# First batch of a delta-rule attention and mixture-of-experts kernel: weights split in three, beta's tile last, the Gram products in two parts, expert weights loaded at once and their low halves moved from GpSimd to VectorE

## The chip, the cores and the metric

The kernel runs on one core of one Trainium2 chip. The time is the device time of the whole program in microseconds (us); the median of three runs of the kernel before is 611.72 us (610.02 to 615.26). The profile is of one more execution of it, which took 614.59 us; the span between its first and last recorded work is 612.7 us.

## The reference

One layer on x of shape (4, 512, 256), float32. `delta_rule` is a recurrence over 512 tokens; the kernel solves it in chunks of 32 tokens.

```python
q = short_conv_silu(x @ Wq, conv_q)      # causal, 4 taps, then silu; k and v alike
q = l2norm(q); k = l2norm(k)             # per head: 8 heads of 32
beta = jax.nn.sigmoid(x @ Wb)
def step(S, inp):                        # one token
    u = b_[..., None] * (v_ - einsum('bhk,bhkv->bhv', k_, S))
    S = S + einsum('bhk,bhv->bhkv', k_, u)
    o = einsum('bhk,bhkv->bhv', q_, S)
o = o * rsqrt(mean(o * o) + 1e-5) * norm_w
x = layernorm(x + o.reshape(b, t, 256) @ Wo)
probs = softmax(x @ Wr); top 2 of 8 experts, weights renormalised
g = einsum('bsh,ehi->besi', x, Wg); u = einsum('bsh,ehi->besi', x, Wu)   # I = 176
y = einsum('besi,eih->besh', silu(g) * u, Wd)
x = layernorm(x + einsum('bse,besh->bsh', combine, y))
```

## The kernel before

The four sequences of 512 tokens ("batches") are worked on one after the other in a software pipeline: while TensorE (PE) runs the experts of batch b-1 and the solve of batch b, the projections of batch b+1 are made in between. Every engine has its own instruction stream, written by hand in program order; engines are tied only by semaphores, so an instruction that waits holds up all behind it on its engine.

Matrix products in full precision are made of three: each operand is split into a high part (rounded to fp32r) and a low part (the rest), `three()` multiplies high by high, high by low and low by high. So the weights have `w_hi` and `w_lo` (for k, q and v), `wb_hi` and `wb_lo` (beta), `gu_hi` and `gu_lo` (the experts' gate and up weights, 8 experts of 704 columns), and x has `xT_hi` and `xT_lo`.

The first batch has nothing to run beside it. Its path is:

- SyncE's queue loads x, then Wk, Wq, Wv, Wo into `big`, and two experts' Wg and Wu into two halves of `h`. PE transposes x (L354), ScalarE (ACT) copies `xT_hi` (L556), VectorE (DVE) subtracts `xT_lo` (L858). DVE then makes `wb_hi`, `w_hi`, `wb_lo`, `w_lo` (L1257 to L1266), each `w` in one instruction of 1536 columns, and the output and router weights (L1270 to L1273).
- PE waits for the whole split (`split_ok`) and makes seven tiles in the order beta, k0, k1, v0, q0, q1, v1, in three PSUM banks. `take_beta` (L862) transposes the beta tile on DVE. For each k and q tile ACT scales it by the last tap (L561) and DVE adds the three others (`convolve`, L873, three instructions that read the bank); for each v tile ACT makes four products (L561, L567) and GpSimd (POOL) adds them (L735).
- ACT applies silu (L596), DVE transposes to tokens (`to_tokens`, L914), ACT squares (L584, L588), DVE sums (L886) and finds the inverse roots (L809 to L825).
- DVE then makes `kn` (L324), the v half of `R` (L919), `knf` (L927), the k half of `R` (L329), `qn` (L922) and the two halves of `rhs1` (L932, L935). `gram` (L344, 128 products of 32 by 64) waits for all of it. ACT takes the right half of the products, P, out of PSUM (`take_p`, L600), and only then DVE takes the left half, A (`take_a`, L939).
- DVE inverts I + A in 32 by 32 blocks: sizes 2 (L945 to L970), 4 (L250, L989), 8 (L997 to L1012), and, after `xT_lo` of the next batch, 16 (L1023 to L1041), and transposes the result (L1044, `TT_done`), for which the solve on PE waits.

The profile's names drop trailing digits: `right` is `right1`, which holds `rhs1`; `tok` holds `kn`, `qn` and `knf` or P; `x` is `x2`.

Experts' weights: for expert j ACT copies `gu_hi` from the staging half (L672, `high_done`), POOL subtracts `gu_lo` (L764, `stage_free`), and SyncE's queue loads expert j+2 into the freed half (L305). Two experts are done before the mask of P (`mask_p`, L725), six after it, while DVE inverts.

Of the kernel before, what the change touches and what calls it, by code (L numbers as in the profile page):

```python
# [73 lines left out]
def build(nc, x, wq, wk, wv, wb, cq, ck, cv, norm_w, wo, wr, wg, wu, wd, out):  # L74
# [9 lines left out]
    with ctx:  # L84
# [78 lines left out]
        def pieces():  # L163
            for e in range(E):
                yield gu_hi[:, :, e, :], gu_lo[:, :, e, :], (wg[e], wu[e]), KT

        PIECES = list(pieces())
        slots = [h[:, k * KT * 2 * I:(k + 1) * KT * 2 * I] for k in range(2)]

        def slot(j):  # L170
            hi = PIECES[j][0]
            n = hi.shape[1] * hi.shape[2]
            return slots[j % 2][:, 0:n].rearrange("p (t n) -> p t n", t=hi.shape[1])

        def loaded(j):

            return 16 * 2 * (j // 2 + 1)

        BETWEEN = [range(0, 2), range(2, 6), range(6, 8)]
# [15 lines left out]
        def due(table, n):  # L195
# [15 lines left out]
        names = """ld_wd ld_x ld_res ld_small ld_late ld_w ld_slot0 ld_slot1 st_out  # L211
            const_ok split_ok stage_free zero_ok
# [48 lines left out]

        TILES = [None, (0, 0), (0, 1), (2, 0), (1, 0), (1, 1), (2, 1)]
        FREED = [("proj_free", 5, 1), ("proj_free", 5, 2), ("proj_free", 5, 3), ("v_products", HG, 1), ("proj_free", 5, 4)]

        def proj_bank(b, n):

            return pa[:, 1 + (n + 2) % 3, :] if b is FIRST else pg[n % 2][:]
# [10 lines left out]
        def _(sp):  # L278
# [17 lines left out]
            stage = big[:, 0:3 * KT * D].rearrange("p (t w n) -> p t w n", t=KT, w=3)  # L296
            for j, w in enumerate((wk, wq, wv)):
                sp.dma_start(stage[:, :, j, :], w.rearrange("(t p) n -> p t n", p=P)).then_inc(s["ld_w"], 16)
            stage_o = big[:, 1536:1536 + HG * D].rearrange("p (g n) -> p g n", g=HG)
            sp.dma_start(stage_o, wo.rearrange("(g p) n -> p g n", p=P)).then_inc(s["ld_w"], 16)  # L300
            for j, (hi, lo, src, n) in enumerate(PIECES):
                if j >= 2:
                    sp.wait_ge(s["stage_free"], j - 1)
                for half, w in enumerate(src):
                    sp.dma_start(slot(j)[:, :, half * I:(half + 1) * I], w.rearrange("(t p) n -> p t n", p=P)).then_inc(s[f"ld_slot{j % 2}"], 16)  # L305
                if j == 1:
# [26 lines left out]
        def _(pe):  # L333
# [23 lines left out]
            def projection(b, n):  # L357
# [5 lines left out]
                if n >= held:  # L363
                    name, per_batch, count = FREED[n - held]
                    pe.wait_ge(s[name], per_batch * b + count)
# [1009 lines left out]
```

## Time and profile before

| | |
|---|---|
| device time, median of 3 runs | 611.72 us (610.02 to 615.26) |
| device time of the profiled execution | 614.59 us |
| its span | 612.7 us |
| busy, PE / PE weight load | 438.1 / 385.8 us |
| busy, DVE / ACT / POOL | 398.8 / 213.8 / 54.8 us |
| first batch's x loaded | 4.9 us |
| first projection starts | 11.88 us |
| Gram products start | 47.84 us |
| A taken from PSUM | 55.51 us |
| inverse ready (`TT_done`), solve starts | 94.13, 94.28 us |

Of the span, the first 94 us hold only work of the first batch; from there PE, DVE and ACT work on two or three batches at once. A row of the timeline gives the start, the time until the last of its instructions ends, the engine, the line, the operation, output<-inputs with their shapes, the count, and in brackets the idle time of that engine just before it with what ended it. SPq and ACTq are the queues' issues of transfers. Rows of the windows view give the busy time of each engine, the granted clock of PE (1.00 is full speed), and the share and rate of the transfer engines. PE's products in float32 have two records each, so 128 products are 256 records.

### The profile page before, as it was taken

How to read it: one execution, taken by the hardware profiler on the slowest of the kernel's cores; microseconds unless marked ns; L12 is line 12 of the kernel's file. 1: busy time of each engine (PE TensorE's matmuls, PEld its weight loads, DVE VectorE, ACT ScalarE, POOL GpSimd, SP SyncE). 2: the span in 40 equal slices, each digit the busy share in tenths (PEclk: the TensorE clock that was granted, in tenths of full speed). 3: DMA queues.
4: the chain of work that ended last, by engine and by line, in shares of the span. 5: the costliest groups of instructions: out<-in, count | busy, mean ns of one | idle time of the engine just before them, and what ended most of it. 6: DMA issues, size and time to landing. Idle time of an engine off the chain costs nothing.

```text
span 612.7 us, 17183 instructions
## 1 busy us (share of the span) xinstructions
PE 438.1 (71%) x7672; PEld 385.8 (63%) x7672; DVE 398.8 (65%) x892; ACT 213.8 (35%) x486; POOL 54.8 (9%) x52
## 2 busy tenths in 40 slices
PE   3505008724539796999879787899697987879994
PEld 2405007614439685778779666788696866779993
DVE  4694993686885837768878677868687332763223
ACT  1622202540024327424244255232342421334441
POOL 2403600220100004001000022010000000000000
PEclk9956558955857998789969896899798989979997
DMA  5032300010000000200000101000001000001001
GB/s 152 0 106 56 111 0 3 3 50 24 2 0 0 2 4 2 60 14 2 2 0 1 37 4 37 2 3 2 0 1 52 22 3 4 0 1 35 1 1 35
DMA packets 14825, 12.79 MB, mean 21 GB/s; under 512 B 2080, under 2 KB 14752, under 8 KB 14752
## 3 DMA queue, kind: packets, MB, share of 16 engines
q1 hardware_dynamic: 13200, 11.67, 6.2%
q8 instruction: 60, 0.98, 0.7%
q10 hardware_dynamic: 1552, 0.03, 0.1%
q14 instruction: 13, 0.11, 0.1%
HBM read 9.60 MB, written 2.10 MB: 19 GB/s over the span
## 4 chain that ended last, share of the span: by engine, by line
PE 52%; DVE 35%; ACT 6%; issue 5%; DMA 1%; DVEq 0%; ACTq 0%
PE pa L344 14%; PE py L500 10%; PE pg L336 8%; PE pg L337 6%; PE pg L338 6%; DVE big L255 3%; PE ph L490 3%; DVE y L873 2%; DVE tok L914 2%; DVE h L1241 2%; PE pa L465 2%; DVE systems L1041 1%; DVE flipped L1044 1%; ACT v_prods L567 1%; DVE systems L1091 1%
## 5 line engine op out<-in xcount | busy, mean ns | idle before, releaser
L336 PE MATMUL pg<-gu_hi,x2T_hi 128*128 128x352 f32 x256 | 101.1, 395 | 13.6 <-ACT uc L652 8.7
L337 PE MATMUL pg<-gu_lo,x2T_hi 128*128 128x352 f32 x256 | 89.5, 350 | 0.0
L338 PE MATMUL pg<-gu_hi,x2T_lo 128*128 128x352 f32 x256 | 89.2, 348 | 0.0
L649 ACT ACTIVATE sg<-pg 128x176 f32<-128x176 f32 x128 | 40.5, 316 | 136.1 <-PE pg L338 136.1
L500 PE MATMUL py<-wd_all,hT 128*128 128x256 f32 x352 | 87.1, 392 | 0.0
L1241 DVE TENSOR_TENSOR h<-sg,uc 128x352 f32<-128x352 f32 x64 | 35.2, 553 | 65.4 <-ACT uc L652 65.4
L500 PEld LDWEIGHTS py<-wd_all,hT 128*128 128x128 f32 x352 | 67.9, 199 | 8.2 <-issue 0.2
L336 PEld LDWEIGHTS pg<-gu_hi,x2T_hi 128*128 128x128 f32 x256 | 53.6, 209 | 17.5 <-ACT uc L652 9.7
L344 PE MATMUL pa<-R,flipped 32*32 32x64 f32 x1024 | 21.9, 258 | 47.9 <-DVE flipped L1044 47.9
L337 PEld LDWEIGHTS pg<-gu_lo,x2T_hi 128*128 128x128 f32 x256 | 54.0, 211 | 0.6
L338 PEld LDWEIGHTS pg<-gu_hi,x2T_lo 128*128 128x128 f32 x256 | 53.8, 210 | 0.0
L652 ACT ACTIVATE uc<-pg,cw 128x176 f32<-128x176 f32 x128 | 51.4, 402 | 6.4 <-DVE cw L1229 6.4
L344 PEld LDWEIGHTS pa<-R,flipped 32*32 32x32 f32 x1024 | 20.6, 135 | 50.5 <-issue 50.5
L735 POOL TENSOR_TENSOR y<-y,v_prods 128x511 f32<-128x511 f32 (+2 forms) x24 | 27.6, 1148 | 216.2 <-ACT v_prods L567 214.9
L344 PE MATMUL pa<-systems,zb 32*32 32x32 f32 x896 | 21.0, 216 | 34.2 <-DVE systems L1091 27.2
L873 DVE SCALAR_TENSOR_TENSOR y<-pg,taps,y 128x511 f32<-128x511 f32 (+2 forms) x36 | 27.0, 749 | 24.2 <-ACT y L561 23.4
L344 PEld LDWEIGHTS pa<-systems,zb 32*32 32x32 f32 x896 | 14.4, 122 | 44.9 <-DVE systems L1091 31.0
L344 PE MATMUL pa<-right,tok 32*32 32x64 f32 x1024 | 21.8, 249 | 25.3 <-DVE right L935 22.6
L344 PEld LDWEIGHTS pa<-right,tok 32*32 32x32 f32 x1024 | 19.8, 129 | 27.6 <-issue 27.6
L344 PEld LDWEIGHTS pa<-R,tok 32*32 32x32 f32 x2048 | 29.9, 105 | 7.6 <-issue 7.6
L660 ACT ACTIVATE hT<-ph 128x512 f32<-128x512 f32 (+1 forms) x48 | 27.0, 563 | 21.0 <-PE ph L490 21.0
L344 PE MATMUL pa<-R,tok 32*32 32x64 f32 x2048 | 33.4, 215 | 1.3 <-issue 1.1
(191 smaller groups left out, 763.7 us busy)
## 6 DMA issues: line engine op xcount, KB each, us to landing
y<-in_L_attn_hidden_states SPq DMA_DIRECT2D x8, 512.0 KB, 3.9
out_x<-x SPq DMA_DIRECT2D x4, 512.0 KB, 3.0
h<-in_L_ffn_Wg SPq DMA_DIRECT2D x8, 176.0 KB, 2.5
h<-in_L_ffn_Wu SPq DMA_DIRECT2D x8, 176.0 KB, 2.7
wd_all<-in_L_ffn_Wd SPq DMA_DIRECT2D x1, 1408.0 KB, 7.9
big<-in_L_attn_Wk SPq DMA_DIRECT2D x1, 256.0 KB, 4.4
big<-in_L_attn_Wq SPq DMA_DIRECT2D x1, 256.0 KB, 4.7
big<-in_L_attn_Wv SPq DMA_DIRECT2D x1, 256.0 KB, 5.0
```

Source lines behind the costliest of these rows:

```text
L255: return eng.tensor_tensor(out4, left.unsqueeze(2).broadcast_to(k4), right.unsqueeze(1).broadcast_to(k4), ALU.mult)
L336: pe.matmul(dst, a_hi, b_hi, start=first, stop=False)
L337: pe.matmul(dst, a_hi, b_lo, start=False, stop=False)
L338: return pe.matmul(dst, a_lo, b_hi, start=False, stop=last)
L344: ins = pe.matmul(dst[rows], left[rows, g * C:g * C + C], right[rows], start=True, stop=True)
L500: last = pe.matmul(py[:, 0:D], hT[:, at, f - f0, :], wd_all[:, f, :], start=f == 0, stop=f == FT - 1)
L649: act.activation(sg[:, n % HELD, :], pg[e % 2][:, 0:I], ACT.Silu)
L652: act.activation(uc[:, n % HELD, :], pg[e % 2][:, I:2 * I], ACT.Copy, scale=cw[:, m % 2, t, e:e + 1]).then_inc(s["gated"], 1)
L660: act.activation(hT[:, k % 2, 0:f1 - f0, :], ph[:, 0:(f1 - f0) * P].rearrange("p (f n) -> p f n", n=P), ACT.Copy).then_inc(s["hT_done"], 1)
L735: pool.tensor_tensor(at, at, v_product(b, hg, shift)[:, 0:T - shift], ALU.add).then_inc(s["v_added"], 1)
L873: ins = dve.scalar_tensor_tensor(at, proj_bank(b, TILES.index((j, hg)))[:, 0:T - shift], taps[:, j, hg, TAPS - 1 - shift:TAPS - shift], at ...
L1241: dve.tensor_tensor(h[:, (e - 1) * I:(e + 1) * I], g2, u2, ALU.mult).then_inc(s["h_done"], 1)
```

## The change

On SyncE's queue Wk, Wv and Wq (in this order, a semaphore each) are followed by Wo and all sixteen loads of the experts' Wg and Wu, which go to eight staging places in `h`, `sg`, `uc` and `x2` with no wait; x of the second batch and Wd come behind them. ACT makes `w_hi` in three instructions, DVE `w_lo` in three; PE's tiles come as k0, v0, k1, q0, v1, q1, beta. DVE's beta split stands ahead of `xT_lo`. On DVE the v half of `R` and the output and router weights come behind `rhs1`. The Gram products run in two parts, first those with the k half of `rhs1` (A), then, after A is taken, those with the q half (P); `knf` of the first batch lies in `x_top_prod`. ACT copies `gu_hi` of all eight experts after `x_split(1)`, DVE subtracts `gu_lo` of five experts before `take_beta(1)` and three after it, and GpSimd has no part in it. From the second batch on nothing else differs.

```diff
+        FIRST_ORDER = [1, 3, 2, 4, 6, 5, 0]
+        FIRST_FREED = [("proj_free", 1), ("v_products", 1), ("proj_free", 2), ("proj_free", 3)]
...
-            for j, w in enumerate((wk, wq, wv)):
-                sp.dma_start(stage[:, :, j, :], w.rearrange("(t p) n -> p t n", p=P)).then_inc(s["ld_w"], 16)
+            for j, w, name in ((0, wk, "ld_wk"), (2, wv, "ld_wv"), (1, wq, "ld_wq")):
+                sp.dma_start(stage[:, :, j, :], w.rearrange("(t p) n -> p t n", p=P)).then_inc(s[name], 16)
...
-            for j, (hi, lo, src, n) in enumerate(PIECES):
-                if j >= 2:
-                    sp.wait_ge(s["stage_free"], j - 1)
-                for half, w in enumerate(src):
-                    sp.dma_start(slot(j)[:, :, half * I:(half + 1) * I], w.rearrange("(t p) n -> p t n", p=P)).then_inc(s[f"ld_slot{j % 2}"], 16)
+            for e in range(E):
+                for half, w in enumerate((wg[e], wu[e])):
+                    sp.dma_start(stages[e][:, :, half * I:(half + 1) * I], w.rearrange("(t p) n -> p t n", p=P)).then_inc(s["ld_gu"], 16)
...
             def projection(b, n):
-                if n == 0:
+                if n == (1 if b is FIRST else 0):
                     pe.wait_ge(s["xT_lo_done"], KT * (b + 1))
...
+                if b is FIRST:
+                    at = FIRST_ORDER.index(n)
+                    pe.wait_ge(s["w_split"], 1 if n in (1, 2) else 2 if n == 3 else 3)
+                    if at >= 3:
+                        name, count = FIRST_FREED[at - 3]
+                        pe.wait_ge(s[name], count)
...
+            def first_gram():
+                pe.wait_ge(s["proj_free"], 5)
+                pe.wait_ge(s["v_products"], HG)
+                pe.wait_ge(s["knf_done"], 1)
+                for part in range(2):
+                    pe.wait_ge(s["rhs1_done"], part + 1)
+                    if part:
+                        pe.wait_ge(s["A_done"], 1)
+                    n = slice(part * C, (part + 1) * C)
+                    for g in range(G):
+                        last = by_head(pa64[:, g, n], knf_of(0), g, rhs1[:, g, n])
+                    last.then_inc(s["mm1_done"], 1)
...
             def take_p(b):
-                act.wait_ge(s["mm1_done"], b + 1)
+                if b is FIRST:
+                    act.wait_ge(s["Rv_done"], 1)
+                act.wait_ge(s["mm1_done"], b + 2)
...
-                if step is None:
-                    high_parts(1)
-                    high_parts(2)
+                if b is FIRST:
+                    act.wait_ge(s["ld_gu"], 16 * 2 * E)
+                    for e in range(E):
+                        act.activation(gu_hi[:, :, e, :], stages[e], ACT.Copy).then_inc(s["high_done"], 1)
...
+            for j, name in ((0, "ld_wk"), (2, "ld_wv"), (1, "ld_wq")):
+                act.wait_ge(s[name], 16)
+                act.activation(w_hi[:, :, j, :], stage[:, :, j, :], ACT.Copy).then_inc(s["w_high"], 1)
...
-            taps_and_silu(0)
+            for n in FIRST_ORDER[:-1]:
+                tap(0, *TILES[n])
+            silu(0, 0)
+            silu(0, 1)
+            tanh_beta(0)
             silu(0, 2)
...
             def take_a(b):
-                dve.wait_ge(s["pt_done"], b + 1)
+                if b is FIRST:
+                    dve.wait_ge(s["mm1_done"], 1)
+                else:
+                    dve.wait_ge(s["pt_done"], b + 1)
...
+                if b is FIRST:
+                    low_parts(range(0, 5))
                 between(0)
+                if b is FIRST:
+                    low_parts(range(5, E)).then_inc(s["split_ok"], 1)
                 between(1)
...
+            x_split(0)
+            for n, j in enumerate((0, 2, 1)):
+                dve.wait_ge(s["w_high"], n + 1)
+                dve.tensor_tensor(w_lo[:, :, j, :], stage[:, :, j, :], wide(w_hi[:, :, j, :]), ALU.subtract).then_inc(s["w_split"], 1)
...
+            def low_parts(experts_of):
+                for e in experts_of:
+                    dve.wait_ge(s["high_done"], e + 1)
+                    last = dve.tensor_tensor(gu_lo[:, :, e, :], stages[e], wide(gu_hi[:, :, e, :]), ALU.subtract)
+                return last
...
             normalise_k(dve, 0)
+            scale_k(dve, 0)
+            k_to_channels(0)
+            to_channels(0, 0)
+            normalise_q(0)
+            to_channels(0, 1)
             normalise_v(0)
-            k_to_channels(0)
-            scale_k(dve, 0)
-            normalise_q(0)
-            to_channels(0, 0)
-            to_channels(0, 1)
+            output_weights()
             dve.wait_ge(s["zero_ok"], 1)
             take_a(0)
```

On VectorE, the start of the program stands so before the change (its instructions up to the first convolution, `wb_wide` lies in `systems`, the loaded weights in `big`, the router's in `zb`):

```order
L858 TENSOR_TENSOR xT_lo<-pa,xT_hi 128x512 x2
L1257 COPY systems<-zb 128x2x4 x2
L1260 CAST wb_hi<-systems 128x256
L1263 CAST w_hi<-big 128x1536
L1265 TENSOR_TENSOR wb_lo<-systems,wb_hi 128x256
L1266 TENSOR_TENSOR w_lo<-big,w_hi 128x1536
L1270 CAST wr_parts<-zb 128x2x8
L1271 TENSOR_SCALAR wo_all<-big,norm_col 128x512
L1273 TENSOR_TENSOR wr_parts<-zb,wr_parts 128x2x8
```

and so after it:

```order
L1259 COPY systems<-zb 128x2x4 x2
L1262 CAST wb_hi<-systems 128x256
L1264 TENSOR_TENSOR wb_lo<-systems,wb_hi 128x256
L853 TENSOR_TENSOR xT_lo<-pa,xT_hi 128x512 x2
L1268 TENSOR_TENSOR w_lo<-big,w_hi 128x2x256 x3
```

The beta weights moved ahead of `xT_lo`, the high part left the engine, and three rows moved down to where the next rows show them.

On VectorE, from the normalised k to the start of the inversion, before the change:

```order
L324 TENSOR_TENSOR tok<-tok,rs 128x1024
L919 TENSOR_TENSOR R<-tok,v_beta 128x32x32
L927 STREAM_TRANSPOSE tok<-tok 128x1024
L329 TENSOR_TENSOR R<-tok,nbeta 128x32x32
L922 TENSOR_TENSOR tok<-tok,rs 128x1024
L932 STREAM_TRANSPOSE right<-R 128x32x32
L935 STREAM_TRANSPOSE right<-tok 128x32x32
L939 STREAM_TRANSPOSE systems<-pa 128x1024
L945 COPY systems<-systems 128x16
```

and after it:

```order
L319 TENSOR_TENSOR tok<-tok,rs 128x1024
L324 TENSOR_TENSOR R<-tok,nbeta 128x32x32
L923 STREAM_TRANSPOSE x_top_prod<-tok 128x1024
L928 STREAM_TRANSPOSE right<-R 128x32x32
L917 TENSOR_TENSOR tok<-tok,rs 128x1024
L931 STREAM_TRANSPOSE right<-tok 128x32x32
L914 TENSOR_TENSOR R<-tok,v_beta 128x32x32
L1273 CAST wr_parts<-zb 128x2x8
L1274 TENSOR_SCALAR wo_all<-big,norm_col 128x512
L1276 TENSOR_TENSOR wr_parts<-zb,wr_parts 128x2x8
L938 STREAM_TRANSPOSE systems<-pa 128x1024
L944 COPY systems<-systems 128x16
```

The first Gram part needs the first four of these rows, where the Gram products needed the first seven before; the row of `R` for v and the three rows of output and router weights now stand between `rhs1` and the taking of A.

On VectorE, behind the inverse of the first batch, the rows after the change (before it L862 follows L1044 at once, and L873 follows that):

```order
L1043 STREAM_TRANSPOSE flipped<-systems 128x32x32
L1281 TENSOR_TENSOR gu_lo<-h,gu_hi 128x2x352 x2
L1281 TENSOR_TENSOR gu_lo<-sg,gu_hi 128x2x352 x2
L1281 TENSOR_TENSOR gu_lo<-uc,gu_hi 128x2x352
L857 STREAM_TRANSPOSE btr<-pg 128x512
L1281 TENSOR_TENSOR gu_lo<-uc,gu_hi 128x2x352
L1281 TENSOR_TENSOR gu_lo<-x,gu_hi 128x2x352 x2
L868 SCALAR_TENSOR_TENSOR y<-pg,taps,y 128x511
```

Eight subtractions came to this place, where none stood.

## Rows read from the trace of the kernel before

**Rows 1.** The chain that ended last, from the page: shares of the span
```profile
PE 52%; DVE 35%; ACT 6%; issue 5%; DMA 1%; DVEq 0%; ACTq 0%
```

**Rows 2.** Timeline, VectorE, up to A: start, time, engine, line, names, idle before
```profile
9.73 0.43 DVE L1265 TENSOR_TENSOR wb_lo<-systems,wb_hi 128x256 fp32r<-128x256 f32 x1
10.07 1.75 DVE L1266 TENSOR_TENSOR w_lo<-big,w_hi 128x1536 fp32r<-128x1536 f32 x1
11.74 0.17 DVE L1270 CAST wr_parts<-zb 128x16 fp32r<-128x16 f32 x1
...
14.92 0.72 DVE L862 STREAM_TRANSPOSE btr<-pa 128x512 f32<-128x512 f32 x1 [2.18 <-PE pa L338]
...
17.57 4.54 DVE L873 SCALAR_TENSOR_TENSOR y<-pa,taps,y 128x511 f32<-128x511 f32 x6 [1.93 <-ACT y L561]
...
30.08 3.63 DVE L914 STREAM_TRANSPOSE tok<-y 128x1024 f32<-128x1024 f32 x3 [2.68 <-ACT y L596]
...
39.52 1.22 DVE L324 TENSOR_TENSOR tok<-tok,rs 128x1024 f32<-128x1024 f32 x1
...
55.51 1.25 DVE L939 STREAM_TRANSPOSE systems<-pa 128x1024 f32<-128x1024 f32 x1 [7.82 <-ACT tok L600]
```

**Rows 3.** Timeline, TensorE and ScalarE in the same stretch
```profile
11.88 0.80 PE L336 MATMUL pa<-xT_hi,wb_hi 128*128 128x512 f32 x1 [4.89 <-DVE w_lo L1266]
...
20.24 1.83 ACT L567 ACTIVATE v_prods<-pa,taps 128x512 f32<-128x512 f32 x3
...
47.84 6.48 PE L344 MATMUL pa<-right,tok 32*32 32x64 f32 x256 [22.61 <-DVE right L935]
```

**Rows 4.** Transfers issued in the first 20 us: size, us from issue to landing
```profile
taps<-in_L_attn_conv_v ACTq DMA_DIRECT2D x1, 4.0 KB, 5.6
```

**Rows 5.** Timeline, first batch's inversion up to size 8, with GpSimd's mask
```profile
56.79 1.08 DVE L945 COPY systems<-systems 128x16 f32<-128x16 f32 x1
57.91 3.91 DVE L961 TENSOR_TENSOR big<-systems 128x32 f32<-128x32 f32 x2
...
59.42 2.35 POOL L725 TENSOR_TENSOR tok<-tok,causal 128x1024 f32<-128x1024 f32 x1
...
75.61 1.28 DVE L1012 TENSOR_REDUCE systems<-big 128x64 f32<-128x512 f32 x2
```

**Rows 6.** Timeline, VectorE, the same lines in the second and third batch
```profile
161.09 0.31 DVE L961 TENSOR_TENSOR big<-systems 128x32 f32<-128x32 f32 x2
...
164.64 0.60 DVE L989 TENSOR_REDUCE systems<-big 128x16 f32<-128x64 f32 x4
...
301.02 0.26 DVE L997 COPY XT<-systems 128x128 f32<-128x128 f32 x1
...
302.68 1.29 DVE L1190 TENSOR_TENSOR x2T_lo<-pa,x2T_hi 128x512 fp32r<-128x512 f32 x2
...
306.52 1.28 DVE L1012 TENSOR_REDUCE systems<-big 128x64 f32<-128x512 f32 x2
```

**Rows 7.** Line L945 in all four batches: duration ns, least, median, most
```profile
L945 DVE COPY systems<-systems x4: 169/626/1143, 56.8 to 413.2; 128x16 f32<-128x16 f32 x4
```

**Rows 8.** Timeline, TensorE, products of 32 by 32 in the outputs
```profile
144.55 2.20 PE L344 MATMUL pa<-systems,flipped 32*32 32x32 f32 x146 [0.91 <-DVE systems L1091]
```

**Rows 9.** Windows: stretch, busy times (PE, PEld, DVE, ACT, POOL), PE's granted clock, transfers
```profile
41.00:48.00 7.00, 0.16 (x8) 0.20 (x12) 6.66 (x6) 0.00 (x0) 0.00 (x0) 0.50 0.83 276
144.00:148.00 4.00, 2.20 (x146) 2.10 (x147) 1.09 (x3) 0.00 (x0) 0.00 (x0) 0.50 0.02 4
...
200.00:613.00 413.00, 349.70 (x5691) 310.37 (x5689) 254.69 (x614) 155.62 (x387) 18.49 (x14) 0.91 0.04 12
```

**Rows 10.** Timeline, VectorE, from the end of the inverse into the solve
```profile
92.22 1.91 DVE L1044 STREAM_TRANSPOSE flipped<-systems 128x1024 f32<-128x1024 f32 x1
99.56 0.72 DVE L862 STREAM_TRANSPOSE btr<-pg 128x512 f32<-128x512 f32 x1 [5.43 <-PE pg L338]
103.79 2.32 DVE L873 SCALAR_TENSOR_TENSOR y<-pg,taps,y 128x511 f32<-128x511 f32 x3 [3.51 <-ACT y L561]
```

More of the change, by code:

```diff
@@ L160, in build @@
         wb_wide = A[:, 0:KT * P].rearrange("p (k n) -> p k n", k=KT)
[L163 to L179, printed above, removed]
+        stage = big[:, 0:3 * KT * D].rearrange("p (t w n) -> p t w n", t=KT, w=3)
+        stage_o = big[:, 1536:1536 + HG * D].rearrange("p (g n) -> p g n", g=HG)
+        room = [h, sg, uc, x2]
+        stages = []
+        for buffer, count in zip(room, (2, 2, 2, 2)):
+            flat = buffer[:] if len(buffer.shape) == 2 else buffer[:].rearrange("p a b -> p (a b)") if len(buffer.shape) == 3 else buffer[:].rearrange("p a b c -> p (a b c)")
+            stages += [flat[:, j * KT * 2 * I:(j + 1) * KT * 2 * I].rearrange("p (t n) -> p t n", t=KT) for j in range(count)]
         def earlier(b, k):
@@ L381, in gram @@
                 for g in range(G):
-                    if b is not FIRST and g >= G // 2 and g % 8 == 0:
+                    if g >= G // 2 and g % 8 == 0:
                         pe.wait_ge(s["otok_done"], HG * (b - 1) + g // 8 - 1)
-                    last = by_head(pa64[:, g, :], knf, g, rhs1[:, g, :])
+                    last = by_head(pa64[:, g, :], knf_of(b), g, rhs1[:, g, :])
                     if g == G // 2 - 1 and step:
@@ L538, in _ @@
             x_transposes(0)
-            pe.wait_ge(s["split_ok"], 1)
-            for n in range(7):
+            for n in FIRST_ORDER:
                 projection(0, n)
-            gram(0)
+            first_gram()
             body(0, True, None)
@@ L667, in _ @@
                 act.dma_start(taps[:, j, :, :], w.rearrange("(g p) n -> p g n", p=P)).then_inc(s["ld_small"], 16)
-            def high_parts(part):
-                for j in BETWEEN[part]:
-                    act.wait_ge(s[f"ld_slot{j % 2}"], loaded(j))
-                    act.activation(PIECES[j][0], slot(j), ACT.Copy).then_inc(s["high_done"], 1)
             def body(b, prepares, step):
@@ L1313, in body @@
                 route(b)
-                if step is None:
-                    dve.wait_ge(s["stage_free"], len(PIECES))
-                    dve.tensor_copy(v_all[:], ss[:, 0:1]).then_inc(s["split_ok"], 1)
                 steps(lambda n: experts(b, n), 0, EARLY)
@@ L1321, in _ @@
             dve.memset(ss[:], 1.0).then_inc(k0, 1)
-            dve.wait_ge(k0, 4)
-            take_beta(0)
+            dve.wait_ge(k0, 3)
             for part in range(2 * HG * (TAPS - 1)):
                 convolve(0, part)
+            take_beta(0)
+            for j in range(2):
+                to_tokens(0, j)
             betas(0)
-            for j in range(3):
-                to_tokens(0, j)
+            to_tokens(0, 2)
             for j in range(2):
```

87 lines of the change are left out of this document (33 added, 54 removed).

## The prediction, made before the changed kernel was timed

> **What bounds the kernel now.** I read the page's chain first, then the windows by stage, then the timeline of the first 94 us, since the diff touches nothing later. The chain is PE 52% and DVE 35% [rows 1]. Those are two regimes: from 200 us on PE is busy 349.7 of 413 us [rows 9], while up to 94 us DVE sets the pace alone. The reader is to see in the timeline that DVE is behind every step there: PE waits 4.89 us for `w_lo` and 22.61 us for `rhs1` [rows 3], DVE waits 2.68 us for the silu and 7.82 us for the Gram products and the copy of P [rows 2], and then it works without a pause until the inverse is there at 92.22 + 1.91 = 94.13 us [rows 10]. The solve and all that follows it start from that moment and are not touched. So a microsecond gained on this path should be a microsecond of the whole, and the sum is a new time for two marks: A taken (55.51 us) and inverse ready (94.13 us).
>
> **The change part by part.**
>
> *Start of the projections.* DVE now waits for the small loads before it does anything. The last of them is issued near 2.4 and takes 5.6 us, so it is there at 8.0 [rows 4]. The four beta instructions (two tiny copies, a cast and a subtraction of 0.43) end about 1.0 later, at 9.0; `xT_lo` (two of 512 columns) ends near 10.3, and `w_lo` of k at a third of 1.75 plus a start, 0.7, near 10.95 [rows 2]. ScalarE's high parts take about 0.6 each from 7.6 us and are ahead of that. PE starts at 11.0 instead of 11.88, with k0.
>
> *Projections to tokens.* The first tile, six products, took from 11.88 to 14.9, when DVE picked it up [rows 2, 3]; so k0 is in PSUM at 13.9 to 14.0. ACT scales it by 14.7, DVE convolves 14.7 to 17.0; the six convolutions of the old row take 4.54, so a tile takes 2.27 [rows 2]. Then the new order costs: ACT spends 2.3 us on v0 (0.6 and three products in 1.83 [rows 3]), so k1 is scaled at 19.0 and DVE stands idle for 2 us. k1 is convolved by 21.3, q0 by 23.6. q1 needs k1's bank: PE 21.3 to 23.0, ACT to 23.7, DVE to 26.1, and beta's transpose to 26.8. Before, the last convolution ended at 27.2, but DVE then waited to 30.08 for ACT, whose last v products and table load stood in the way. Now ACT loads the table at 23.7, silu of k is done at 26.1, q at 27.1, tanh 27.4, v (GpSimd's sums end near 26.3) at 28.4. DVE transposes 26.7 to 30.5 with the betas between. From the end of the third transpose (33.71 before) to `kn` the old trace takes 39.52 - 33.71 = 5.8 [rows 2]. So `kn` starts at 36.35 instead of 39.52: **3.2 us**.
>
> *Gram in two parts.* Four DVE instructions at a pitch of about 1.2 instead of seven stand before PE: it starts at 41.3 instead of 47.84. Part one is 128 products of 32 columns. Their price is not in the old Gram row (256 records of 64 columns in 6.48, 25.3 ns each [rows 3]), but the outputs are of this shape: 146 records in 2.20, 15.1 ns each, at the same clock of 0.50 [rows 8, 9]. So 256 records take 3.85 and end at 45.3. Beside them DVE does `qn`, the second `rhs1` and v's `R` (to 44.7), and the output and router weights, 0.8 us from 11.74 to 12.52 [rows 2], to 45.5. A is taken at 45.5 instead of 55.51: with the 3.2 above this is **10.0 us**. The two arrive together, so either being late costs at once; the upper bound is 25.3 ns a record for part one, 6.5 us, which makes A 2.4 us later, the lower one nothing. I take 15.1 since shape and clock are the same.
>
> The Trainium skill has a rule against this step: in "TensorE: Matmul & The Clock Gate", Part 1, start to start never falls below about 25 ns however narrow a product is. By that, 256 records would take 6.4 us and A would be taken at about 47.8. The outputs' row, 15.1 ns a record, disagrees, as four head blocks run side by side.
>
> *Part two and P.* It waits for A (46.75), runs 3.85 to 50.85, ACT copies P by 51.9, GpSimd masks it 51.95 to 54.3, x of the second batch is transposed in time for `xT_lo`. None of this is waited for by DVE but through the mask.
>
> *Inversion without GpSimd.* From L945 to the end of size 8 the first batch takes 75.61 + 1.28 - 56.79 = 20.1 us [rows 5]. The same lines in later batches take 4.15 (L961 to L989) and 6.78 less 1.2 of a foreign pair in between (L997 to L1012), together 9.8 with a gap, and L945 0.17 at its fastest: 10.0 in all [rows 6, 7]. The excess of 10.1 us lies where GpSimd is at work: L961 twice takes 3.91 instead of 0.31 and ends at 61.82, when the mask ends at 59.42 + 2.35 = 61.77 [rows 5, 6]. GpSimd's eight subtractions go, the mask stays. By 51.95 DVE has reached L255 of size 8, a product of two SBUF tensors; its second one then stands until the mask ends, 2.1 us. So size 8 ends at 46.8 + 10.0 + 2.1 = 58.9. The bounds of the mask's cost are 0 (it falls on reductions) and 2.35. `xT_lo` (1.2) and size 16, unchanged with its 16.05, end at 76.1 instead of 94.13. **8.0 us** more, 18.0 in all.
>
> *Low parts on DVE.* Eight at 704 columns; from 0.43 for 256 and 1.75 for 1536 columns [rows 2] about 0.82 each, 6.6 in all. Five (4.1) stand where DVE idled 5.43 us for beta's tile, three (2.5) where it idled 3.51 us [rows 10]. I cost them at nothing; without that cover they cost up to 6.6. ACT's eight high parts (about 0.75 each) follow `x_split(1)` and end near 61, long before. GpSimd's next sums come some 10 us after the last low part. No other wait is new: the 4.35 MB up to the sixteenth load are done near 17 us even at the 276 GB/s of a later load [rows 9], and x of the second batch, behind them in SyncE's queue, still waits for `rs_done` (36 us) and is needed at 52.
>
> *Sum.* 612.7 - 18.0 = 594.7 us of span, 596.6 of device time against the profiled 614.59. The profiled execution was 2.9 us above the median of the three, so against that median I expect 611.7 - 18.0 = 593.7.
>
> **The rivals.**
>
> - *Part one is not cheaper than half* (25 ns a record). For it: its weight loads are as many as before. Against: the outputs' row. Then 596. Chance 0.08.
> - *GpSimd was not what stretched DVE*, the first pass through these lines is slow of itself. For it: only first-batch rows are long. Against: L945 is again slow in a later batch (up to 1143 ns, 169 at its fastest [rows 7]), where only a mask runs. Then only 10.0 is gained: 601.7. Chance 0.05.
> - *The small loads come late.* Twelve more loads of 176 KB follow the first four on SyncE's queue; if the small ones had to share until the bulk is through, they would be there near 15 us, DVE would hold `xT_lo` and everything behind it for 7 us: 600.7. Against: the last one landed 5.6 us after its issue with bulk loads queued before and behind it [rows 4]. Chance 0.05. The Trainium skill, in "DMA: Bandwidth & Descriptors", Queues, rings and completion order, has each DMA engine take turns between queue rows, packet by packet; by this rule the small loads on ACT's row would not wait for SyncE's bulk.
> - *The low parts push the solve.* If they cost all their 6.6 us: 600.3. It decides above 5.43 + 3.51 us. Chance 0.06.
> - *PE's clock, slower than before.* The experts' stages get 0.91 of the clock [rows 9]. With the first 94 us denser the granted clock there might fall. To lose 18 us and 6 more, PE's 52% of the chain, 319 us, must grow by 7.5%: 0.91 to 0.85. At 0.88 it only eats half of the gain. Against it: from the solve on the order of all engines is the same, so PE's pauses are too. Then 618 or more. Chance 0.02.
>
> **How the numbers follow.** My forecast, within 589.5 to 597.5, has 0.74, and the rivals as above. The lower end is the mask's cost gone (2.1) and a median 2 us lower as the three runs scatter; the upper end of the range takes in the rivals at 600 to 601. Likeliest 593.7, range 589.5 to 601. One per cent, 6.1 us, is about what a measurement of this kernel can tell from no change: faster by more than that takes all cases but the clock's and mixtures of two rivals, 0.95; within it 0.03; slower 0.02.
>
> **What would show it.** In the changed profile: first projection at 11.0; `kn` at 36.4; first Gram part 41.3 to 45.3 and A taken at 45.5; L960 twice in 0.3 us; one stall of some 2 us beside the mask; inverse ready at 76.1; DVE idle about 1 us before beta's transpose even with five low parts ahead of it; and every mark from the solve on 18 us earlier. It would be wrong if `w_lo` of k came after 12 us, if DVE waited for part one, if L250 or L255 were still long with GpSimd idle, or if later marks moved by less than the inverse did.

## The result, and the profile after

The changed kernel takes 587.69 us (median of 4 runs, 586.47 to 590.17) against 612.75 us of the kernel before, run beside it (4 runs, 610.02 to 615.26): a ratio of 0.9618 with a 95% interval of 0.957 to 0.9666, so 25.1 us gained where 18.0 were forecast. As a ratio the forecast was 0.9706 (593.7 to 611.7). A run over 1.5% above the fastest of its kernel, as 593.54 and 592.75 below, counts in the medians given here and not in the ratios. The profiled execution took 590.17 us, its span 588.4 us, 24.3 less than the span before.

The chain that ended last, from the page of the kernel after, answers to [rows 1]:

```profile
PE 56%; DVE 32%; issue 6%; ACT 5%; DMA 1%; ACTq 0%; DVEq 0%
```

VectorE has lost share and TensorE gained it: 35% of 612.7 us are 214, 32% of 588.4 are 188. The timeline of the kernel after, VectorE, answers to [rows 2, 5, 10]:

```profile
7.54 0.25 DVE L1259 COPY systems<-zb 128x8 f32<-128x8 f32 x2 [2.74 <-DMA taps<-in_L_attn_conv_v]
...
9.68 1.88 DVE L1268 TENSOR_TENSOR w_lo<-big,w_hi 128x512 fp32r<-128x512 f32 x3
...
35.32 1.22 DVE L319 TENSOR_TENSOR tok<-tok,rs 128x1024 f32<-128x1024 f32 x1
...
46.65 1.25 DVE L938 STREAM_TRANSPOSE systems<-pa 128x1024 f32<-128x1024 f32 x1 [2.51 <-PE pa L339]
...
48.15 0.31 DVE L960 TENSOR_TENSOR big<-systems 128x32 f32<-128x32 f32 x2
...
55.27 2.93 DVE L245 TENSOR_TENSOR big<-systems,Y 128x512 f32<-128x512 f32 x2
...
74.86 1.91 DVE L1043 STREAM_TRANSPOSE flipped<-systems 128x1024 f32<-128x1024 f32 x1
...
79.79 0.88 DVE L1281 TENSOR_TENSOR gu_lo<-uc,gu_hi 128x704 fp32r<-128x704 f32 x1
...
82.95 0.72 DVE L857 STREAM_TRANSPOSE btr<-pg 128x512 f32<-128x512 f32 x1 [2.27 <-PE pg L333]
...
87.18 2.32 DVE L868 SCALAR_TENSOR_TENSOR y<-pg,taps,y 128x511 f32<-128x511 f32 x3 [1.14 <-ACT y L570]
```

`kn` starts at 35.32 (forecast 36.35), A is taken at 46.65 (45.5), L960 is back at 0.31 for its two, the inverse is ready at 74.86 + 1.91 = 76.77 (76.1). These marks came out within 1.2 us, and up to the inverse 17.4 us are gained where 18.0 were forecast. So the 7 us beyond the forecast lie later, where the prediction had said that nothing changes. TensorE and GpSimd in the timeline of the kernel after, up to the first inverse, answer to [rows 3, 5]:

```profile
10.51 0.76 PE L331 MATMUL pa<-xT_hi,w_hi 128*128 128x512 f32 x1 [3.46 <-DVE w_lo L1268]
...
40.23 2.47 PE L339 MATMUL pa<-right,x_top_prod 32*32 32x32 f32 x169 [15.75 <-DVE right L928]
...
44.71 1.39 PE L339 MATMUL pa<-right,x_top_prod 32*32 32x32 f32 x87 [2.01 <-issue]
```
```profile
54.71 2.35 POOL L731 TENSOR_TENSOR tok<-tok,causal 128x1024 f32<-128x1024 f32 x1 [28.81 <-ACT tok L604]
```

Both executions are cut by marks that each has: A taken (L939 before, L938 after), the inverse's transpose (L1044, L1043), A of the second batch, the routing weights `cw` of the first batch (L1229, L1232), and the second inverse's transpose.

| us | to A | A to inverse | inverse to second A | to `cw` | `cw` to second inverse | to the end |
|---|---|---|---|---|---|---|
| before | 55.51 | 36.71 | 66.41 | 25.10 | 28.15 | 400.8 |
| after | 46.65 | 28.21 | 67.92 | 25.12 | 22.97 | 397.5 |
| gain | 8.9 | 8.5 | -1.5 | 0 | 5.2 | 3.3 |

Up to `cw` the gain has even fallen, to 15.8 us. The surprise stands in the fifth column. TensorE in the timeline of the kernel before, at the end of the first batch's router products and at its first expert product:

```profile
178.82 0.35 PE L481 MATMUL pa<-wr_parts,x2T_lo 128*128 128x8 f32 x1
184.04 0.66 PE L336 MATMUL pg<-gu_hi,x2T_hi 128*128 128x352 f32 x1 [4.87 <-DVE v_all L1317]
```

The same place in the kernel after:

```profile
162.99 0.35 PE L491 MATMUL pa<-wr_parts,x2T_lo 128*128 128x8 f32 x1
163.20 0.64 PE L331 MATMUL pg<-gu_hi,x2T_hi 128*128 128x352 f32 x1
```

Before, TensorE stood 4.87 us between router and experts; after, it goes straight on. What it stood for is VectorE's copy to `v_all`. In the timeline of the kernel before it is the first instruction behind the routing:

```profile
183.73 0.19 DVE L1229 TENSOR_TENSOR cw<-routing 128x32 f32<-128x32 f32 x1
183.84 0.14 DVE L1317 COPY v_all<-ss 128x1 f32<-128x1 f32 x1
```

The copy takes 0.14 us and computes nothing that is used: it carries the third signal of `split_ok`, which says that GpSimd's low parts are all there. The old code waited for that behind `route(0)`, so TensorE also waited for the whole routing. The changed code signals behind the last low part, some 80 us earlier. Of this, the diff shown with the change has only the new signal; these lines of it go with that:

```diff
-                    pe.wait_ge(s["split_ok"], 3)
+                    pe.wait_ge(s["split_ok"], 2)
...
-                    dve.wait_ge(s["stage_free"], len(PIECES))
-                    dve.tensor_copy(v_all[:], ss[:, 0:1]).then_inc(s["split_ok"], 1)
```

The granted clock (third number from the end) in the windows of the kernel before, the 7 us behind the wait:

```profile
183.70:187.00 3.30, 2.96 (x10) 2.96 (x11) 0.26 (x2) 0.61 (x2) 0.00 (x0) 0.50 0.00 0
187.00:191.00 4.00, 4.00 (x20) 3.93 (x19) 1.91 (x3) 1.91 (x5) 0.00 (x0) 0.61 0.00 0
```

and in the kernel after, from its `cw` on:

```profile
167.90:171.20 3.30, 2.94 (x19) 2.62 (x18) 1.97 (x4) 2.78 (x9) 0.00 (x0) 1.00 0.00 0
```

TensorE was at the lower of its two levels behind the old wait, and at the upper one after `cw` in the kernel after, where it had by then run expert products for 4.7 us.

### The profile page after: what moved, and what is told of

Same layout as the page of the kernel before. It is cut to its first block, busy times and chain, and to the rows that moved or that the text cites. A ratio compares the mean times of both kernels' runs of the same rounds, so it can differ in the third digit from the quotient of the medians.

```text
span 588.4 us, 17705 instructions
## 1 busy us (share of the span) xinstructions
PE 437.2 (74%) x7928; PEld 384.3 (65%) x7928; DVE 395.6 (67%) x900; ACT 214.9 (37%) x489; POOL 41.1 (7%) x44
## 4 chain that ended last, share of the span: by engine, by line
PE 56%; DVE 32%; issue 6%; ACT 5%; DMA 1%; ACTq 0%; DVEq 0%
PE pa L339 16%; PE py L510 10%; PE pg L331 9%; PE pg L333 7%; PE pg L332 7%; DVE big L245 3%; PE ph L500 3%; DVE tok L909 2%; PE pa L475 2%; DVE h L1244 2%; DVE systems L1040 1%; DVE flipped L1043 1%; ACT v_prods L576 1%; DVE systems L1094 1%; DVE ss L881 1%
## 5 line engine op out<-in xcount | busy, mean ns | idle before, releaser
L331 PE MATMUL pg<-gu_hi,x2T_hi 128*128 128x352 f32 x256 | 99.6, 389 | 10.8 <-ACT uc L656 10.8
L332 PE MATMUL pg<-gu_lo,x2T_hi 128*128 128x352 f32 x256 | 88.3, 345 | 0.0
L500 PE MATMUL ph<-ident,h 128*128 128x128 f32 x176 | 27.2, 273 | 4.0 <-ACT hT L664 3.0
L617 ACT ACTIVATE R<-pa 128x512 f32<-128x512 f32 x16 | 9.6, 598 | 48.6 <-PE pa L339 48.6
```

The source lines that it names most:

```text
L331: pe.matmul(dst, a_hi, b_hi, start=first, stop=False)
L332: pe.matmul(dst, a_hi, b_lo, start=False, stop=False)
L500: last = pe.transpose(ph[:, (f - f0) * P:(f - f0 + 1) * P], h[:, f * P:(f + 1) * P], ident[:])
```

## The experiments

The theory (A) is that this removed wait is worth some 5 us; the rival (B) is that the 7 us come from something else, such as the granted clock's luck in later stages or the scatter of single executions, and the signal's place is worth nothing. Other runs undo the parts of the change one by one.

### The late signal put back, and the early one alone

In the changed kernel, the copy and its signal again behind the routing:

```diff
                 route(b)
+                if b is FIRST:
+                    dve.tensor_copy(v_all[:], ss[:, 0:1]).then_inc(s["split_ok"], 1)
...
-                    pe.wait_ge(s["split_ok"], 2)
+                    pe.wait_ge(s["split_ok"], 3)
```

> The changed kernel with the last signal for the first experts given where it was before the change: VectorE gives it behind the routing of batch 0 (one small copy), and TensorE waits for three signals instead of two. Nothing else changes. Theory A (the 7 us beyond the forecast came mainly from this wait, which the change removed: TensorE stood 4.9 us behind the routing, then ran its first experts at the granted clock 0.50): about 5 us slower than the changed kernel, 592 to 594 us, with an idle time of about 5 us on TensorE ahead of its first expert product, and the second batch's inverse ready 5 us later. Theory B (the surplus is the granted clock's luck in later stages): within 1.5 us of the changed kernel, 587 to 589.

In the kernel before, the signal without VectorE: TensorE waits for GpSimd's own semaphore.

```diff
-                    pe.wait_ge(s["split_ok"], 3)
+                    pe.wait_ge(s["stage_free"], len(PIECES))
...
-                if step is None:
-                    dve.wait_ge(s["stage_free"], len(PIECES))
-                    dve.tensor_copy(v_all[:], ss[:, 0:1]).then_inc(s["split_ok"], 1)
```

> The kernel before, with one edit: TensorE's first experts wait for GpSimd's eighth low part itself instead of for VectorE's copy behind the routing; the copy and its wait are gone. Theory A: 5 us faster than the kernel before, about 607 to 608 us, all of it between the routing of batch 0 (183.7 us) and the second batch's inverse. Theory B: within 1.5 us of the kernel before.

With the late signal the changed kernel takes 594.1 us (591.93 to 598.5), 0.9718 of the kernel before (0.9653 to 0.9783); against the changed kernel's 0.9618 that is 1.0% or 6.1 us slower (the two intervals just touch; against the 0.9595 of the changed kernel's second set of runs, below, they lie apart). Its waits, from 154 to 176 us, and its window from 170 us:

```profile
PE pg L331 <- DVE v_all L1325: 4.9, 1, 4.9
```
```profile
170.00:174.00 4.00, 3.51 (x12) 3.51 (x13) 0.40 (x3) 0.61 (x2) 0.00 (x0) 0.51 0.00 0
```

The wait is back with 4.9 us, the clock behind it is 0.51, and from `cw` to the second inverse it takes 26.89 instead of 22.97. The kernel before with the early signal takes 605.75 us (602.93 to 607.4), 0.9894 (0.9837 to 0.9952). Its window behind `cw`:

```profile
183.00:187.00 4.00, 3.60 (x24) 3.29 (x23) 2.33 (x6) 3.00 (x9) 0.00 (x0) 1.00 0.00 0
```

From `cw` to the second inverse: 22.96, against 28.15 in the first profile of the kernel before and 26.82 in the second. Removing the wait gives 5.7 us (611.46 to 605.75; 3 to 10 by the interval) without the rest of the change; putting it back takes 3.9 us in its own stretch with the rest there. Theory A holds for 4 to 6 us; of B scatter is left, as the next runs show. The late-signal kernel's profile also shows a scatter of its own at the start: its small loads came late, VectorE's first copy is at 8.73, the first projection at 11.71, and A at 48.66. These 2.0 us belong to that one execution; what part of them is in the 6.1 us between medians isn't known.

### Both kernels once more

> The changed kernel once more, unchanged, for its scatter. If the surplus over the forecast is the wait removed behind the routing, its marks repeat: A to inverse 28.2 us, routing to the second batch's inverse 23.0 us, first projection between 10.4 and 11.8 as the small loads land; 586 to 590 us. If luck of the granted clock had part in it, the stretch from the second inverse to the end (397.5 us in its first profile, 400.8 in that of the kernel before) comes out 2 us or more longer.

> The kernel before, once more, for a second profile of it. Expected: A taken at 55.4 to 55.6, the first inverse begun at 92.0 to 92.3, routing to the second batch's inverse 28.1 us, and from the second inverse to the end between 395 and 401 us, as the granted clock falls.

The changed kernel: 590.18 us (588.25 to 592.49, 6 runs), 0.9595 (0.9553 to 0.9636) against 614.37 beside it (11 runs). This median lies inside the range of the forecast (589.5 to 601), but both ratios, 0.9618 and 0.9595, lie below the forecast's 0.9706 with their whole intervals. A at 47.20, A to inverse 28.22, `cw` to second inverse 22.97: the same as in its first profile. The kernel before, once more: 613.63 us in one run, A at 56.02, then 38.31, and 26.82. The last column of the table does not repeat. From the second inverse to the end the profiles that keep the old start took 400.8, 397.8 and 394.6, the nine others 395.8 to 400.0; the means are 397.7 and 397.5. The 3.3 us in it are scatter. Roughly, the length goes with TensorE's granted clock over this stretch: 0.89 or 0.90 in the three profiles that took over 399 us, 0.91 in the two under 396.

### GpSimd takes the low parts again

In the changed kernel, the eight subtractions behind the mask on GpSimd and none on VectorE:

```diff
                 mask_p(b)
+                if b is FIRST:
+                    for e in range(E):
+                        pool.wait_ge(s["high_done"], e + 1)
+                        last = pool.tensor_tensor(gu_lo[:, :, e, :], stages[e], wide(gu_hi[:, :, e, :]), ALU.subtract)
+                    last.then_inc(s["split_ok"], 1)
...
-                    low_parts(range(0, 5))
-                    low_parts(range(5, E)).then_inc(s["split_ok"], 1)
```

VectorE also waits for them before it writes over `x2`, where one of the staging places lies.

> The changed kernel with the eight low parts of the expert weights back on GpSimd, behind the mask, all weights loaded at once as in the changed kernel; VectorE waits for them before it writes x2. They then run from about 58 to 72 us, beside the inversion. Forecast's theory (a VectorE instruction with two SBUF inputs stands while GpSimd works on SBUF): VectorE's copies and products between 58 and 72 us stretch, its reductions and its reads of PSUM do not, and the inverse is ready 5 to 8 us later; 592 to 596 us. Rival (the first pass was slow of itself or because of the loads): the inverse at 76.8 us as in the changed kernel, the time the same or 0.5 us less.

It takes 595.5 us (594.63 to 597.68), 0.9741 (0.9678 to 0.9805). From A to the inverse 34.28 instead of 28.21: of the 8.5 us which this stretch gave, 6.1 are gone. Its timeline beside GpSimd's work (the second row of GpSimd is the second instruction of the first row's pair):

```profile
60.54 1.28 DVE L858 TENSOR_TENSOR xT_lo<-pa,xT_hi 128x512 fp32r<-128x512 f32 x2
62.45 5.49 POOL L771 TENSOR_TENSOR gu_lo<-sg,gu_hi 128x704 fp32r<-128x704 f32 x2
64.23 3.71 POOL L771 TENSOR_TENSOR gu_lo<-sg,gu_hi 128x704 fp32r<-128x704 f32 x1
62.76 3.65 DVE L245 TENSOR_TENSOR big<-systems,XT 128x2048 f32<-128x2048 f32 x1
66.34 2.68 DVE L245 TENSOR_TENSOR x_top_prod<-systems,XT 128x1024 f32<-128x1024 f32 x1
69.05 2.29 DVE L1034 TENSOR_REDUCE Y<-big 128x128 f32<-128x2048 f32 x1
```

The kernel after, the product and the reduction of the same size:

```profile
61.04 2.29 DVE L245 TENSOR_TENSOR big<-systems,XT 128x2048 f32<-128x2048 f32 x1
64.50 2.29 DVE L1029 TENSOR_REDUCE Y<-big 128x128 f32<-128x2048 f32 x1
```

The product of two tensors in SBUF is stretched from 2.29 to 3.65 us; the reduction, with one input, keeps its 2.29, and the pair of subtractions that read PSUM its 1.28. (One copy within SBUF, L1027, is stretched too, from 0.37 to 0.99.) GpSimd's first pair, beside VectorE's last size-8 reductions and its reads of PSUM, takes 3.32 us, the others, which meet products, 4.3 to 5.5. So both engines lose, above all where VectorE's operands both come from SBUF. The Trainium skill, in "SBUF — State Buffer", Who interferes with whom, says that the two engines share one pair of ports, which the one that comes first holds for its whole instruction. The trace agrees. GpSimd's instruction from 62.45 to 64.26 was under way when VectorE's product began at 62.76; the product ends at 66.41, 2.15 us behind it, where it takes 2.29 alone. GpSimd's next one, from 64.23, ends at 67.94, 1.53 us behind the product, where one alone takes 1.66. So each stood nearly until the other's instruction was over. The mask does the same in the kernel after: it ends at 57.06, and the pair of products from 55.27 ends at 58.20, 1.14 us behind it, where the pair takes 1.29 alone.

### One Gram part instead of two

```diff
-                for part in range(2):
-                    pe.wait_ge(s["rhs1_done"], part + 1)
-                    if part:
-                        pe.wait_ge(s["A_done"], 1)
-                    n = slice(part * C, (part + 1) * C)
-                    for g in range(G):
-                        last = by_head(pa64[:, g, n], knf_of(0), g, rhs1[:, g, n])
-                    last.then_inc(s["mm1_done"], 1)
+                pe.wait_ge(s["rhs1_done"], 2)
+                for g in range(G):
+                    last = by_head(pa64[:, g, :], knf_of(0), g, rhs1[:, g, :])
+                last.then_inc(s["mm1_done"], 2)
...
 # take_p: ScalarE copies P behind A
+                    act.wait_ge(s["A_done"], 1)
```

> The changed kernel with the Gram products of the first batch in one part of 64 columns again, started when both halves of rhs1 are there; A is taken first, then P. Forecast's theory (the split saves the late start and halves the products): TensorE starts about 2.3 us later than in the changed kernel, takes 6.5 us without a pause, A is taken 2.3 to 2.6 us later and the inverse is ready by as much later, less up to 1.65 us if the mask falls elsewhere: 589 to 590.5 us. Rival (the pauses of 2.0 and 1.5 us inside the two parts, put down to issue, come with narrow products and eat what the split gives): A taken less than 1 us later, and the kernel within 1 us of the changed one.

It takes 595.79 us (590.98 to 597.05), 0.9677 (0.9628 to 0.9726). Its timeline:

```profile
43.55 5.36 PE L339 MATMUL pa<-right,x_top_prod 32*32 32x64 f32 x256 [18.15 <-DVE right L928]
...
49.44 1.25 DVE L935 STREAM_TRANSPOSE systems<-pa 128x1024 f32<-128x1024 f32 x1 [4.37 <-PE pa L339]
```

From `kn` to A it takes 13.19 (36.25 to 49.44) instead of 11.33 (35.32 to 46.65): the split is worth 1.9 us. The records of 64 columns cost 5.36 / 256 = 20.9 ns and run without a pause, while the narrow ones cost 2.47 / 169 = 14.6 ns and then stop for 2.01 us. The 20.9 mix two clocks, as the windows of this run show (the first number behind the last bracket is the granted clock):

```profile
43.55:45.50 1.95, 1.95 (x76) 1.95 (x80) 1.52 (x4) 0.00 (x0) 0.00 (x0) 0.50 0.09 24
45.50:47.50 2.00, 2.00 (x109) 1.95 (x101) 0.00 (x0) 0.00 (x0) 0.00 (x0) 0.74 0.00 0
47.50:48.90 1.40, 1.40 (x89) 1.24 (x86) 0.00 (x0) 0.00 (x0) 0.00 (x0) 1.00 0.04 12
```

That is 25.7 ns a record at 0.50 and 15.7 at 1.00. In the kernel after, the clock stays at 0.50 from 40 to 54 us, over both narrow parts and their pauses; in the kernel before, the wide products took 6.48 us, at 0.50 up to 52.0 us. The split gains 1.50 us on the products (5.36 against 2.47 + 1.39) and starts them 2.39 earlier behind `kn` (4.91 against 7.30), and loses 2.01 in the pause: 1.88 in all. Against the 6.48 us of the kernel before it would be 1.1 more. By its median this kernel is 5.6 us slower than the changed one, timed beside it; its marks up to the first inverse explain 2.5 of that (49.44 and 28.50 against 47.20 and 28.22), and the rest stays open.

### The beta weights behind `w_lo`, and the mask late

The first moves VectorE's wait for the small loads and the four beta instructions behind the three `w_lo`; ScalarE's first tile then waits for the small loads itself:

```diff
-            dve.wait_ge(s["ld_small"], 16 * 4)
-            # the four beta instructions
             x_split(0)
             for n, j in enumerate((0, 2, 1)):
                 dve.wait_ge(s["w_high"], n + 1)
                 dve.tensor_tensor(w_lo[:, :, j, :], stage[:, :, j, :], wide(w_hi[:, :, j, :]), ALU.subtract).then_inc(s["w_split"], 1)
+            dve.wait_ge(s["ld_small"], 16 * 4)
+            # the four beta instructions
```

> The changed kernel with VectorE's wait for the small loads and the four beta instructions behind w_lo instead of ahead of xT_lo; ScalarE waits for the small loads ahead of its first tap. In three profiles the first projection started at 10.51, 10.74 and 11.71 us, as the last small load landed at 7.5, 7.8 and 8.7. Theory (that load sets the start of the whole chain, and its landing differs from run to run): first projection near 9.1 us in any run, the beta instructions lie in VectorE's idle 2.6 us ahead of the first convolution, and A and the inverse are 1.4 to 2.5 us earlier: 585.5 to 586.5 us. Rival (ScalarE's high parts or the loads of the weights are next, within 0.5 us): gain under 0.5 us.

The second holds GpSimd's mask of the first batch back until VectorE has done the first five low parts:

```diff
             def mask_p(b):
+                if b is FIRST:
+                    pool.wait_ge(s["stage_free"], 1)
...
-                    low_parts(range(0, 5))
+                    low_parts(range(0, 5)).then_inc(s["stage_free"], 1)
```

> The changed kernel with GpSimd's mask of P of the first batch held until VectorE has made the fifth low part, that is into VectorE's idle 2.3 us ahead of the beta transpose of the second batch. Theory (the mask stretches the second pair of size-8 products from 1.29 to 2.93 us and nothing else): that pair takes 1.29 again, the inverse is ready 1.6 us earlier after A is taken (26.6 instead of 28.2 us), and the kernel 1.0 to 1.6 us faster. Rival (the mask now stretches a low part or comes late for the P products): the 1.6 us come back by the outputs of batch 0.

> The changed kernel with both edits together: the beta weights behind w_lo, and the mask of P held until the fifth low part. Theory: the two are independent, the first ahead of A and the second behind it, so the gains add up: the inverse is ready 3 us earlier than in the changed kernel, 583.5 to 585.5 us, faster than both kernels. Rival: with an earlier A the first batch waits elsewhere (loads of the second x, high parts on ScalarE), and less than 2 us are left.

The first edit: 586.34 us (583.96 to 593.54), 0.9524 (0.9476 to 0.9573), against 590.18 of the changed kernel beside it. Its timeline:

```profile
9.72 0.76 PE L331 MATMUL pa<-xT_hi,w_hi 128*128 128x512 f32 x1 [2.10 <-DVE w_lo L1262]
...
10.70 0.24 DVE L1265 COPY systems<-zb 128x8 f32<-128x8 f32 x2
```

The projections start 0.8 us earlier and `kn` 0.45 (34.87). But A is taken at 46.46 and the inverse's transpose starts at 74.95, against 46.65 and 74.86 in the first profile of the changed kernel and 47.20 and 75.42 in the second. The 1.4 to 2.5 us that were expected at these marks did not come, and the 3.8 us between the medians are more than the marks explain; the intervals of the two ratios touch. The start no longer hangs on a transfer of 4 KB, whose landing put VectorE's first copy anywhere from 7.40 to 8.73 us in the kernels which wait for it there.

The second edit: 586.94 us (582.14 to 589.31), 0.9537 (0.9486 to 0.9588). Its timeline, the pair that stood beside the mask, and the mask where it is now:

```profile
55.76 1.29 DVE L245 TENSOR_TENSOR big<-systems,Y 128x512 f32<-128x512 f32 x2
...
79.60 2.38 POOL L733 TENSOR_TENSOR tok<-tok,causal 128x1024 f32<-128x1024 f32 x1 [53.65 <-DVE gu_lo L1283]
...
81.33 0.72 DVE L859 STREAM_TRANSPOSE btr<-pg 128x512 f32<-128x512 f32 x1 [1.81 <-PE pg L333]
```

The pair takes 1.29 instead of 2.93, and A to inverse is 26.58 instead of 28.21: the stall was worth 1.6 us, as expected. The median is 3.2 us below that of the changed kernel, again more than the marks explain. The mask now lies where VectorE is idle anyway for 1.81 of its 2.38 us.

Both together: 586.32 us (583.12 to 592.75, 6 runs), 0.9555 (0.9507 to 0.9602), against 0.9595 and 0.9618 of the changed kernel in its two sets of runs. In the marks the gains add: the inverse's transpose starts at 73.08 instead of 75.42, where the edits alone gave 74.95 and 73.71. These 2.3 us (1.8 against the first profile) are less than the 3 that were expected, and the time misses its 583.5 to 585.5. In the time the kernel can't be told from either edit alone, and its interval overlaps that of the changed kernel. By its marks up to the inverse it is the best version, by its time less than one per cent ahead.

### One split of the weights instead of three

The projections wait for the third `w_split` at once:

```diff
-                    pe.wait_ge(s["w_split"], 1 if n in (1, 2) else 2 if n == 3 else 3)
+                    pe.wait_ge(s["w_split"], 3)
```

> The changed kernel, where TensorE's first projection waits for the whole split of the q, k and v weights (all three thirds) instead of for k's alone. Expected from the changed kernel's row (three thirds in 1.88 us): the first projection starts 1.2 us later after xT_lo, and kn by the same; A is taken 1.2 us later. If the chain is bound by ScalarE's taps of v instead, kn is less than 0.5 us later.

One run, 591.26 us. Its timeline:

```profile
8.17 0.25 DVE L1259 COPY systems<-zb 128x8 f32<-128x8 f32 x2 [3.38 <-DMA taps<-in_L_attn_conv_v]
...
12.35 0.76 PE L331 MATMUL pa<-xT_hi,w_hi 128*128 128x512 f32 x1 [4.67 <-DVE w_lo L1268]
```

From VectorE's first copy to the first projection 4.18 us instead of 2.97: the split by three is worth 1.2 us at the start, two thirds of `w_lo`. From the first copy to `kn` it takes 29.45 us (37.62 less 8.17), where the six other profiles with the same start took 27.8 to 28.7, so at least 0.8 of it arrives there. The one time of a whole run can't show so little.

## Why the prediction was wrong

The forecast was 593.7 us with a range from 589.5; 587.69 lies below it. The direction was right, and so was the mechanism at the start, with 17.4 of 18.0 us up to the inverse. The size was not, as a second mechanism was missed. That the median fell outside the range by 1.8 us owes something to scatter too: the second set of runs gave 590.18.

- **The step that failed**: "The solve and all that follows it start from that moment and are not touched", and with it "since the diff touches nothing later". The diff does touch something later: the wait for `split_ok` at TensorE's first experts, and the copy behind the routing that gave it. That copy takes 0.14 us, and the prediction put what hangs on it at nothing, with no row for it. The change took away a stall of 4.87 us at 179 to 184 us and a stretch at clock 0.50 behind it. Measured: 5.2 us between the marks (3.9 in the second profile of the kernel before), 5.7 us alone in the kernel before, 3.9 us when put back. 18.0 + 5.2 would have given 588.5 for the median, 0.8 above what was measured; that it comes so near is partly luck, as other misses cancel (see the sum below).
- **Start of the projections**: forecast 11.0, measured 10.51, and 9.53 to 12.35 over the later kernels. The mechanism holds (PE starts behind `w_lo` of k, `w_lo` behind the small loads).
- **Projections to tokens**: 35.32 against 36.35, gain 4.2 instead of 3.2. In the second profile of the changed kernel 35.87, 3.65.
- **Gram in two parts**: the price of a record was right, 14.6 ns against 15.1 (22.9 with the pause). The Trainium skill's floor of about 25 ns ("TensorE: Matmul & The Clock Gate", Part 1) did not show here either. But the forecast had one stretch of 3.85 us and there are two with 2.01 us of "issue" between them, so part one took 40.23 to 46.10, 5.9 us instead of 3.85. VectorE idled 2.51 us for it, where the forecast had none. A came 1.15 us later than forecast. The rival "part one is not cheaper than half" named this size (6.5 us) for another reason. The pause could have been read beforehand. The row that gave the price, 146 records in 2.20 us, ends at such a pause, and the next row of TensorE in the timeline of the kernel before is

```profile
148.27 1.66 PE L344 MATMUL pa<-systems,flipped 32*32 32x32 f32 x108 [1.52 <-issue]
```

With it, 254 records take 5.4 us (144.55 to 149.93). The price of a record was taken for the price of the stream.

- **Inversion without GpSimd**: 8.5 us against 8.0. The mask's stall was forecast at 2.1 and is 1.6; the kernel with the late mask shows that it is the mask. "GpSimd was not what stretched DVE" falls, since with the subtractions back on GpSimd 6.1 us of the 8.5 are gone.
- **Low parts on VectorE cost nothing**: no run shows a cost. Ahead of beta's transpose 2.27 us of idle time are left, ahead of the convolutions 1.14. Yet the stretch from the first inverse to the second A is 1.5 us longer than before, and over all profiles it took 66.4 to 67.6 us in the three with the old start and 67.1 to 70.9 in the nine with the new one. The low parts are not shown to be the cause: with them on GpSimd it is 67.28, within the same spread. In the first pair of profiles TensorE's issue pauses in this stretch grew from 4.1 to 5.2 us and its clock in 6 us of it fell from 1.00 to 0.89. Most of the spread among the nine goes with the granted clock: four took 69.3 to 70.9 us, and in these it stands at 0.72 to 0.83 from 24 to 30 us behind the start of the inverse's transpose, where the five at 67.1 to 68.2 and the old start have 1.00. The rest, some 1 us, no run here isolates.
- **Sum**: 8.9 + 8.5 - 1.5 + 5.2 = 21 us are gained up to the second inverse. The span shows 24.3, the medians 25.1. The rest, 3 to 4 us, lies in the last stretch, whose length varies by 4 to 6 us between profiles that keep the same start, and its cause, beyond the granted clock that goes with it, stays open.

## What to carry to other kernels

List every wait that a diff removes, renumbers or gives another signaller, and look up in the trace who waits there, however small the instruction is that carries it: a copy of 0.14 us as a signal puts the whole queue of its engine ahead of the waiter, here 4.9 us of routing. Read a row's price together with the pause behind it. Then check "nothing later changes" against the marks of the trace one by one. Keep GpSimd's work in SBUF away from stretches in which VectorE multiplies two SBUF tensors, and put it where VectorE reduces, reads PSUM or idles; and put no wait for a small transfer ahead of work that doesn't need it.

## What the runs showed of the hardware that was not expected

A stream of 32 by 32 products stopped after the same number of records in each part, also the second. TensorE in the timeline of the kernel after, the Gram's second part:

```profile
48.05 2.52 PE L339 MATMUL pa<-right,x_top_prod 32*32 32x32 f32 x169 [1.94 <-DVE systems L938]
52.09 1.39 PE L339 MATMUL pa<-right,x_top_prod 32*32 32x32 f32 x87 [1.53 <-issue]
```

TensorE waited for nothing that the trace shows: 2.01 us in part one and 1.53 in part two, after 169 records each, and so in every profile with the two parts (1.5 to 2.3 us). The outputs stopped after 146 records. The 256 records of 64 columns, at 20.9 ns each, ran through. It fits an instruction stream that is supplied more slowly than narrow products consume it; no run here varied that. And the slowing between GpSimd and VectorE goes both ways: a pair of GpSimd's subtractions took 3.32 us beside VectorE's reductions and 5.49 beside its products, of which one took 3.65 instead of 2.29.
